# Coarser dependency names for two LayerNorm tiles, and a sigmoid that writes its gate in place, in an eight-core RWKV-and-FFN layer

## The chip, the cores and the metric

The kernel runs on one Trainium2 chip, on all 8 of its cores. Each core takes one of the 8 sequences of the batch and works alone: the program is the same on every core and the cores exchange nothing. The metric is the device time of one execution in microseconds (us), of the slowest core. Before the change it is 4513.76 us, the median of 3 executions (4505.81 to 4514.53).

A core has five engines with a queue of instructions each: TensorE (PE, matrix multiplies; its weight loads are shown apart as PEld), VectorE (DVE), ScalarE (ACT), GpSimd (POOL) and SyncE (SP). Each runs its own instructions in program order, and waits for the others by semaphores.

## The reference, cut to what matters

For a sequence of 4096 tokens with 1024 features:

```python
def _attn(x, ...):                       # RWKV time mixing and channel mixing
    xn = _ln(x); xp = _shift(xn)
    k = (xn * mix_k + xp * (1 - mix_k)) @ Wk
    v = (xn * mix_v + xp * (1 - mix_v)) @ Wv
    r = sigmoid((xn * mix_r + xp * (1 - mix_r)) @ Wr)
    x = x + r * _wkv(k, v, time_decay, time_first) @ Wo   # _wkv: a scan over tokens
    yn = _ln(x); yp = _shift(yn)
    kk = square(relu((0.5 * yn + 0.5 * yp) @ Wfk))        # 1024 -> 4096
    return x + sigmoid(yn @ Wfr) * (kk @ Wfv)             # 4096 -> 1024

def _ffn(x, ...):                        # weights are int codes times group scales
    y = silu(_ln(x) @ dequant(fc1_q, fc1_scales) + fc1_bias)
    return x + 0.5 * (y @ dequant(fc2_q, fc2_scales) + fc2_bias)

x = layernorm(x + _attn(x)); x = layernorm(x + _ffn(x))
```

## The kernel before, in words

Each core works through its 4096 tokens in 8 blocks of 512, numbered h = 0 to 7 (`h0` to `h7` in tags). A block of 512 x 1024 values lies in SBUF in one of two layouts. In the token layout (`x0`, `Q`, `T2`, and the bf16 tiles `ztm` and `zt2`) the tile is 128 x 4096: four groups j = 0 to 3 of 128 tokens, each 1024 features wide. In the feature layout (`TA`, `TB`) it is eight chunks ci = 0 to 7 of 128 features by 512 tokens.

A LayerNorm is done in the token layout. `ln_tile` takes the sum of a group on DVE (L499), its mean (L502, L505), and the sum of squares on ACT with `Square` (L508); the squares themselves are thrown away into `ztm` or `zt2`. `ln_fin` turns the four sums into 1/sqrt with a Ln and an Exp on ACT (L520, L523) and then normalises on DVE, one instruction of 128 x 1024 for each j (L527; in `stage_mid` the same is written out in L910). Below these four instructions are called z0 to z3. `emit_transpose` brings the result to the feature layout: for each chunk ci four 128 x 128 transposes on PE (L550, one for each j) into one of two PSUM banks, and one ACT instruction that reads the bank (L556).

In a block the stages follow each other so:

- `stage_mix_vr`, `stage_attn`: products with Wk, Wv and Wr, eight output chunks `mo` of 8 matmuls each (`kvr_mm`, L620). After each v product DVE runs the two scans, and ACT a Ln and an Exp of the divisor (L688, L692), which give `T2`. After each r product ACT takes the sigmoid (L712) into a small tile `rsg`, and DVE multiplies by `T2` (L715) into slot 24 + mo of the large tile `bigbf`. The r products use the two PSUM banks `psO2` and `psO3` in turn, so r product mo can begin when the sigmoid of mo - 2 has read its bank. The sigmoid of mo is put into the program after the r product of mo + 1 (`sig_fns`), and `rsg` is a single tile, so each sigmoid but the first waits for the multiply before it. Then come the product with Wo (L739, L745), the sums (L753, L757), the second LayerNorm from `Q` into `ztm`, its transposes into `TA`, the shift-and-add into `TB` (L770 to L781) and the product with Wfr (L791, L797).
- `stage_fA`: the 1024 to 4096 product (L847), Relu on ACT (L869), square on DVE (L873), and the 4096 to 1024 product (L815). At its fifth step the first LayerNorm of block h + 1 is put in (`stage_pre`: a load of `x0`, then `ztm`). Its transposes (`stage_tr1`) come after `stage_fA`.
- `stage_mid`: a LayerNorm of `T2` into `zt2` (L910), its transposes into `TB`, and a LayerNorm from `T2` into `Q` (L527).
- `stage_fB`: the second FFN. `stage_tail`: the last LayerNorm and the store.

Block 0 has more to do. All weights come in as f32 or int32, and are made into bf16 scratch copies in HBM while block 0 runs. `pump_pair` puts two cast jobs into the program: a load, a cast on ACT (L344) and on DVE (L349), and a store by a DMA that POOL issues (L354); there are two such pairs after each r product of block 0. The quantised weights are made in `stage_fA` of block 0 (`make_quant`); those of the second product use `zt2` as a scratch tile between two DVE instructions (L459, L464).

Order and waits come from the class `Sched`. Every operation is put down with the names of the buffers that it reads and writes, in the order of the Python code; each engine keeps that order. A reader waits for the last writer of a name, and a writer waits for the last writer and for all readers since. A name is only a string: nothing ties it to a part of a tile. Waits are left out only between two PE instructions; between two instructions of DVE, or of ACT, they stand, as waits for the engine's own semaphore. Before the change the quarters of `ztm` and `zt2` have names of their own, `ztm_0` to `ztm_3` and `zt2_0` to `zt2_3`; `Q` and `T2` have one name each.

Of the kernel before, what the change touches and what calls it, by code (L numbers as in the profile page):

```python
# [8 lines left out]
BF16 = mybir.dt.bfloat16  # L9
# [158 lines left out]
def build_program():  # L168
# [54 lines left out]
    with contextlib.ExitStack() as st:  # L223
# [177 lines left out]
        def make_quant(wname, qh, scr, is_w1, m):  # L401
# [29 lines left out]
            def emit_rest():  # L431
# [14 lines left out]
                for c in range(2):  # L446
                    sl = (2 * m + c) % 4
                    ss = slice(512 * sl, 512 * (sl + 1))
                    cs = slice(512 * c, 512 * (c + 1))
                    qb, sb = f"stq{sl}", f"scbc{c}"  # L450
                    if is_w1:
                        E("vector", lambda e, o=o, c=c, ss=ss, cs=cs: e.scalar_tensor_tensor(
                            out=stb[:, o + 512 * c:o + 512 * (c + 1)],
                            in0=stq[:, ss], scalar=-128.0,
                            in1=scbc[:, cs], op0=OP.add, op1=OP.mult),
                          reads=[qb, sb], writes=[f"stb{par}"],
                          tag=f"su_{wname}{m}d{c}")
                    else:
                        E("vector", lambda e, ss=ss: e.tensor_scalar(  # L459
                            out=zt2[:, ss], in0=stq[:, ss], scalar1=-128.0,  # L460
                            scalar2=0.5, op0=OP.add, op1=OP.mult),
                          reads=[qb], writes=[f"zt2_{sl // 2}"],
                          tag=f"su_{wname}{m}dh{c}")
                        E("vector", lambda e, o=o, c=c, ss=ss, cs=cs: e.tensor_tensor(  # L464
                            out=stb[:, o + 512 * c:o + 512 * (c + 1)],
                            in0=zt2[:, ss], in1=scbc[:, cs], op=OP.mult),
                          reads=[f"zt2_{sl // 2}", sb], writes=[f"stb{par}"],
                          tag=f"su_{wname}{m}d{c}")
# [22 lines left out]
        def bbuf(slot):  # L491
            return f"bg{slot}"

        def ln_tile(tag, j, srcten, srcbuf, sg, dumpten, dumpbuf):
# [16 lines left out]
                bias=snm[:, j:j + 1], accum_out=svs[:, j:j + 1]),  # L511
              reads=[srcbuf], sreads=[bnm],
              writes=[f"{dumpbuf}_{j}" if dumpbuf in ("ztm", "zt2")
                      else dumpbuf, bvs],
              tag=f"{tag}_q{j}")

        def ln_fin(tag, srcten, srcbuf, dstten, dstbuf, sg, post_cb=None):
# [8 lines left out]
            for j in range(TT):  # L526
                E("vector", lambda e, j=j: e.tensor_scalar(  # L527
                    out=dstten[:, 1024 * j:1024 * (j + 1)],
                    in0=srcten[:, 1024 * j:1024 * (j + 1)],
                    scalar1=sm[:, j:j + 1], scalar2=srs[:, j:j + 1],  # L530
                    op0=OP.subtract, op1=OP.mult),
                  reads=[srcbuf], sreads=[bm, brs],
                  writes=[f"{dstbuf}_{j}" if dstbuf in ("ztm", "zt2")
                          else dstbuf],
                  tag=f"{tag}_z{j}")
                if post_cb is not None:
                    post_cb(j)
# [7 lines left out]
        def emit_transpose(tag, srcten, srcbuf, dstten, dstbuf, gv, bv, gname, bname):  # L545
            for ci in range(KT):
                pst = psT0 if ci % 2 == 0 else psT1
                pbn = f"psT{ci % 2}"
                for j in range(TT):
# [3 lines left out]
                        ident_sb[:]),  # L553
                      reads=[f"{srcbuf}_{j}", "ident_sb"], writes=[pbn],
                      tag=f"{tag}_t{ci}_{j}")
                E("scalar", lambda e, ci=ci, pst=pst: e.activation(  # L556
# [71 lines left out]
        def stage_attn(h):  # L628
# [25 lines left out]
            for mo in range(KT):  # L654
# [50 lines left out]
              reads=["s_wo@0", "s_wo@1"], writes=["wsm0"], tag=f"{hh}_ldo0")  # L705
            sig_fns = []
            for mo in range(KT):
                ps, psn = kvr_mm(hh, mo, wsm[1], "wsm1", wsm[2], "wsm2", 16,
                                 f"{hh}_rmm", pool=RPS)

                def mkf(mo=mo, ps=ps, psn=psn):
                    E("scalar", lambda e: e.activation(  # L712
                        out=rsg[:], in_=ps[:], func=AF.Sigmoid),
                      reads=[psn], writes=["rsg"], tag=f"{hh}_sg{mo}")
                    E("vector", lambda e: e.tensor_tensor(  # L715
                        out=bigbf[:, 512 * (24 + mo):512 * (25 + mo)],
                        in0=rsg[:], in1=T2[:, 512 * mo:512 * (mo + 1)],
                        op=OP.mult),
                      reads=["rsg", "T2"], writes=[bbuf(24 + mo)],
                      tag=f"{hh}_gt{mo}")  # L720
# [176 lines left out]
        def stage_mid(h):  # L897
# [11 lines left out]
            for j in range(TT):  # L909
# [133 lines left out]
```

How the kernel before makes its waits and increments, by code:

```python
        def run_stream(eng_name, eng):  # L150
            for it in items:
                if DMA_QUEUES.get(it["stream"], it["stream"]) != eng_name:
                    continue
                for s, v in sorted(it["waits"].items()):
                    eng.wait_ge(sems[s], v)
                inst = it["fn"](eng)
                if it["signals"]:
                    step = 16 if it["stream"] in DMA_QUEUES else 1
                    assert inst is not None, f"item {it['idx']} {it['tag']}"
                    inst.then_inc(sems[it["skey"]], step)
```

## Time and profile before

| | |
|---|---|
| median of 3 executions | 4513.76 us |
| all of them | 4505.81, 4513.76, 4514.53 us |
| the profiled execution | 4505.81 us |
| its span on the slowest core (core 6) | 4504.1 us |
| spans of the eight cores | 4468.0 to 4504.1 us |
| granted TensorE clock, mean of a core | 0.807 to 0.812 of full speed |
| busy on core 6: PE, DVE, ACT, POOL | 66%, 33%, 24%, 4% |

The span is from the first to the last instruction of a core; the execution's time is 1.7 us above it. Busy shares are means over the whole span. No engine is busy all the time, so what counts at each place is which engine waits for which. The granted clock is the TensorE clock that the chip allowed, as a share of full speed; it is 0.5 or 1.0 in a short stretch, so a mean of 0.81 is a mixture.

### The profile page before, as it was taken

What the parts mean: (1) busy time and instruction counts of PE and PEld (TensorE: products, weight loads), DVE (VectorE), ACT (ScalarE), POOL (GpSimd) and SP (SyncE); (2) the same over time, 40 slices, a digit from 0 to 9 for tenths busy, and PEclk for the clock granted to TensorE, in tenths of its full rate; (3) what the DMA queues carried; (4) which work ended last, traced back from release to release, by engine and by line L of the source; (5) the groups of instructions that cost most, each with busy time, mean ns of one, the idle gap of its engine ahead of it and who ended that gap; (6) DMA issues with size and microseconds to landing.
All of it is one profiled execution on the core that took longest, in us unless ns stands there. A gap on an engine that the chain in (4) does not pass through costs nothing.

```text
span 4504.1 us, 40767 instructions; the slowest of 8 cores (4468.0 to 4504.1 us)
## 1 busy us (share of the span) xinstructions
PE 2960.7 (66%) x11611; PEld 1205.4 (27%) x11840; DVE 1471.8 (33%) x2843; ACT 1084.0 (24%) x1670; POOL 169.5 (4%) x292
## 2 busy tenths in 40 slices
PE   1121279978558774868476947796587658774966
PEld 0000022223223321323133313342233223331422
DVE  3221232431642146222632163215411552136121
ACT  1122132213132212221232123131313132212221
POOL 2112201110000000000000000000000000000000
PEclk9555566679879896989788978987798879897988
DMA  6555445543223331324132422333233314341323
GB/s 155 154 176 182 166 136 178 187 133 110 101 89 108 101 131 54 124 87 129 75 106 87 129 91 93 111 115 105 80 117 108 115 54 131 96 150 54 107 92 112
DMA packets 260842, 521.07 MB, mean 116 GB/s; under 512 B 26081, under 2 KB 81633, under 8 KB 250386
## 3 DMA queue, kind: packets, MB, share of 16 engines
q1 hardware_dynamic: 178096, 387.52, 26.5%
q0 software_dynamic: 24192, 79.28, 5.3%
q10 hardware_dynamic: 58338, 51.66, 4.1%
q8 instruction: 103, 1.69, 0.2%
q14 instruction: 113, 0.93, 0.1%
HBM read 457.54 MB, written 60.82 MB: 115 GB/s over the span
## 4 chain that ended last, share of the span: by engine, by line
PE 42%; DMA 21%; DVE 19%; ACT 8%; issue 7%; POOL 1%; DVEq 1%; ACTq 1%; SPq 0%; POOLq 0%
PE psO L815 15%; PE psA L847 9%; PE psB L847 8%; DMA fvb<-s_w 4%; DMA fvb<-s_fv 3%; DMA s_fv<-stb 2%; DVE stB_sum L499 2%; DVE bigbf L587 2%; DMA s_w<-stb 2%; DVE sc_bb L578 2%; PE psO L620 2%; DVE sc_aa L668 2%; DMA stf<-L_attn_Wfk 2%; DVE sc_bb L679 2%; PE psO L797 1%
## 5 line engine op out<-in xcount | busy, mean ns | idle before, releaser
L815 PE MATMUL psO<-fvb,bigbf 128*128 128x512 bf16 x4012 | 1060.0, 397 | 227.2 <-DMA fvb<-s_w 71.2
L815 PEld LDWEIGHTS psO<-fvb,bigbf 128*128 128x128 bf16 x4096 | 393.2, 100 | 839.6 <-issue 458.0
L847 PE MATMUL psB<-TB,fkb 128*128 128x512 bf16 x1999 | 519.2, 402 | 45.7 <-DMA fkb<-s_fk 35.8
L620 PE MATMUL psO<-bigbf,wsm 128*128 128x512 bf16 x993 | 291.9, 455 | 380.8 <-ACT rsg L712 247.6
L847 PE MATMUL psA<-TB,fkb 128*128 128x512 bf16 x2008 | 505.8, 394 | 16.5 <-DMA fkb<-s_fk 8.1
L873 DVE TENSOR_TENSOR bigbf<-bigbf 128x512 bf16<-128x512 bf16 x256 | 108.4, 425 | 676.3 <-ACT bigbf L869 676.3
L940 DVE SCALAR_TENSOR_TENSOR T<-Q,psO 128x512 f32<-128x512 f32 x64 | 44.0, 688 | 854.9 <-PE psO L933 849.1
L847 PEld LDWEIGHTS psB<-TB,fkb 128*128 128x128 bf16 x2048 | 206.4, 102 | 327.8 <-issue 126.4
L550 PE MATMUL psT<-ident_sb,ztm 128*128 128x128 bf16 x512 | 73.8, 290 | 330.3 <-DVE ztm L527 190.6
L620 PE MATMUL psA<-bigbf,wsm 128*128 128x512 bf16 x255 | 97.3, 502 | 294.0 <-DVE sc_ekv L657 90.7
L847 PEld LDWEIGHTS psA<-TB,fkb 128*128 128x128 bf16 x2048 | 204.9, 101 | 284.7 <-issue 73.3
L508 ACT ACTIVATE zt<-T,stB_nm 128x1024 bf16<-128x1024 f32 x64 | 73.5, 1148 | 852.0 <-DVE stB_m L505 852.0
L620 PEld LDWEIGHTS psO<-bigbf,wsm 128*128 128x128 bf16 x1024 | 111.9, 112 | 563.3 <-issue 485.9
L688 ACT ACTIVATE sc_bb<-sc_bb,ce 128x512 f32<-128x512 f32 x64 | 46.2, 721 | 462.9 <-DVE vcb L685 462.9
L344 ACT ACTIVATE stb<-stf 128x1024 bf16<-128x1024 f32 x60 | 62.7, 1054 | 364.3 <-DMA s_fv<-stb 66.5
L869 ACT ACTIVATE bigbf<-psB 128x512 bf16<-128x512 f32 x128 | 76.3, 596 | 299.6 <-PE psB L847 265.4
L925 ACT ACTIVATE bigbf<-psA,vfb 128x512 bf16<-128x512 f32 x128 | 88.0, 687 | 237.1 <-PE psA L847 237.0
L925 ACT ACTIVATE bigbf<-psB,vfb 128x512 bf16<-128x512 f32 x128 | 87.9, 687 | 233.3 <-PE psB L847 233.3
L882 DVE TENSOR_TENSOR sc_ekv<-T,psO 128x512 f32<-128x512 f32 x64 | 44.0, 687 | 305.7 <-PE psO L815 302.9
L739 PE MATMUL psO<-wsm,bigbf 128*128 128x512 bf16 x249 | 102.3, 411 | 62.0 <-DMA wsm<-s_wo 44.2
L869 ACT ACTIVATE bigbf<-psA 128x512 bf16<-128x512 f32 x128 | 76.4, 597 | 270.6 <-PE psA L847 232.5
L550 PEld LDWEIGHTS psT<-ident_sb,ztm 128*128 128x128 bf16 x512 | 44.0, 123 | 362.2 <-issue 360.5
(136 smaller groups left out, 2976.8 us busy)
## 6 DMA issues: line engine op xcount, KB each, us to landing
fkb<-s_fk SPq DMA_DIRECT2D x256, 256.0 KB, 2.8
fvb<-s_fv SPq DMA_DIRECT2D x256, 256.0 KB, 2.7
fkb<-s_w SPq DMA_DIRECT2D x256, 256.0 KB, 2.7
fvb<-s_w SPq DMA_DIRECT2D x256, 256.0 KB, 2.8
stq<-L_ffn_fc_q ACTq DMA_DIRECT2D x128, 256.0 KB, 4.5
x<-xcore SPq DMA_DIRECT2D x8, 2048.0 KB, 10.1
wsm<-s_wk SPq DMA_DIRECT2D x16, 1024.0 KB, 7.1
wsm<-s_wv SPq DMA_DIRECT2D x16, 1024.0 KB, 8.7
```

What stands on the lines that cost most here:

```text
L499: E("vector", lambda e, j=j: e.reduce_sum(out=ssum[:, j:j + 1], in_=srcten[:, 1024 * j:1024 * (j + 1)], axis=AX.X), reads=[srcbuf], writes ...
L550: E("tensor", lambda e, ci=ci, j=j, pst=pst: e.transpose(pst[:, 128 * j:128 * (j + 1)], srcten[:, 1024 * j + 128 * ci:1024 * j + 128 * (ci ...
L578: E("vector", lambda e, ci=ci: e.tensor_tensor(out=sc_bb[:, 1:512], in0=TA[:, 512 * ci + 1:512 * (ci + 1)], in1=TA[:, 512 * ci:512 * (ci + ...
L587: E("vector", lambda e, ci=ci, vm=vm: e.scalar_tensor_tensor(out=bigbf[:, 512 * (slot + ci) + 1:512 * (slot + ci + 1)], in0=sc_bb[:, 1:512 ...
L620: E("tensor", lambda e, mo=mo, k=k, ps=ps, wt=wt: e.matmul(ps[:], wt[:, 1024 * (k % 4) + 128 * mo:1024 * (k % 4) + 128 * (mo + 1)], bigbf[ ...
L668: E("vector", lambda e, mo=mo, ese=ese: e.tensor_tensor_scan(out=sc_aa[:], data0=ew_t[:, ese], data1=sc_ekv[:], initial=vca[:, mo:mo + 1], ...
L739: E("tensor", lambda e, p0=p0, wt=wt, k=k, gsl=gsl: e.matmul(p0[:], bigbf[:, gsl], wt[:, 1024 * (k % 4):1024 * (k % 4) + 512], start=(k == ...
L815: E("tensor", lambda e, mm=mm, j=j, mpar=mpar, sl=sl: e.matmul(psO[j][:], bigbf[:, 512 * mm + 128 * j:512 * mm + 128 * (j + 1)], fvb[:, 10 ...
L847: E("tensor", lambda e, m=m, k=k, ps=ps, par=par: e.matmul(ps[:], fkb[:, 1024 * par + 128 * k:1024 * par + 128 * (k + 1)], TB[:, 512 * k:5 ...
L869: E("scalar", lambda e, ps=ps, m=m: e.activation(out=bigbf[:, 512 * m:512 * (m + 1)], in_=ps[:], func=AF.Relu), reads=[psn], writes=[bbuf( ...
L873: E("vector", lambda e, m=m: e.tensor_tensor(out=bigbf[:, 512 * m:512 * (m + 1)], in0=bigbf[:, 512 * m:512 * (m + 1)], in1=bigbf[:, 512 * ...
L925: E("scalar", lambda e, m=m, ps=ps: e.activation(out=bigbf[:, 512 * m:512 * (m + 1)], in_=ps[:], func=AF.Silu, bias=vfb1[:, m:m + 1]), rea ...
```

## The change

Two things change, and neither changes what is computed.

First, `ztm` and `zt2` get one name each. The normalising instructions, the discarded squares and the scratch use of `zt2` all write the whole name, and the transposes read the whole name.

Second, the tile `rsg` is gone. The sigmoid writes its result straight into its slot of `bigbf`, and the multiply works on that slot in place. Both stand in the program right behind their r product, where they stood one product later before; the list `sig_fns` is gone.

```diff
@@ make_quant
-                          reads=[qb], writes=[f"zt2_{sl // 2}"],
+                          reads=[qb], writes=["zt2"], ...
-                          reads=[f"zt2_{sl // 2}", sb], writes=[f"stb{par}"],
+                          reads=["zt2", sb], writes=[f"stb{par}"],
@@ ln_tile
-              writes=[f"{dumpbuf}_{j}" if dumpbuf in ("ztm", "zt2")
-                      else dumpbuf, bvs],
+              reads=[srcbuf], sreads=[bnm], writes=[dumpbuf, bvs],
@@ ln_fin
-                  writes=[f"{dstbuf}_{j}" if dstbuf in ("ztm", "zt2")
-                          else dstbuf],
+                  reads=[srcbuf], sreads=[bm, brs], writes=[dstbuf],
@@ emit_transpose
-                      reads=[f"{srcbuf}_{j}", "ident_sb"], writes=[pbn],
+                      reads=[srcbuf, "ident_sb"], writes=[pbn], ...
@@ stage_attn
-            sig_fns = []
             for mo in range(KT):
                 ps, psn = kvr_mm(hh, mo, wsm[1], "wsm1", wsm[2], "wsm2", 16,
                                  f"{hh}_rmm", pool=RPS)
-                def mkf(mo=mo, ps=ps, psn=psn):
-                    E("scalar", lambda e: e.activation(
-                        out=rsg[:], in_=ps[:], func=AF.Sigmoid),
-                      reads=[psn], writes=["rsg"], tag=f"{hh}_sg{mo}")
-                    E("vector", lambda e: e.tensor_tensor(
-                        out=bigbf[:, 512 * (24 + mo):512 * (25 + mo)],
-                        in0=rsg[:], in1=T2[:, 512 * mo:512 * (mo + 1)],
-                        op=OP.mult),
-                      reads=["rsg", "T2"], writes=[bbuf(24 + mo)], ...
-                sig_fns.append(mkf)
-                if mo > 0:
-                    sig_fns[mo - 1]()
+                E("scalar", lambda e, mo=mo, ps=ps: e.activation(
+                    out=bigbf[:, 512 * (24 + mo):512 * (25 + mo)], in_=ps[:],
+                    func=AF.Sigmoid),
+                  reads=[psn], writes=[bbuf(24 + mo)], tag=f"{hh}_sg{mo}")
+                E("vector", lambda e, mo=mo: e.tensor_tensor(
+                    out=bigbf[:, 512 * (24 + mo):512 * (25 + mo)],
+                    in0=bigbf[:, 512 * (24 + mo):512 * (25 + mo)],
+                    in1=T2[:, 512 * mo:512 * (mo + 1)], op=OP.mult),
+                  reads=[bbuf(24 + mo), "T2"], writes=[bbuf(24 + mo)], ...
                 if h == 0:
                     pump_pair()
                     pump_pair()
-            sig_fns[KT - 1]()
@@ stage_mid
-                  writes=[f"zt2_{j}"], tag=f"{hh}_z3{j}")
+                  reads=["T2"], sreads=["stBm", "stArs"], writes=["zt2"],
```

What stands in the queues before and after, at three places. The first is DVE at `stage_mid`: z0 to z3 into `zt2` (L910 before, L897 after), then the four of the LayerNorm into `Q`. `sem_vector` is DVE's own semaphore. Before:

```order
L910 TENSOR_SCALAR zt<-T,stB_m,stA_rs 128x1024 [waits sem_scalar,sem_vector]
L910 TENSOR_SCALAR zt<-T,stB_m,stA_rs 128x1024 x3
L527 TENSOR_SCALAR Q<-T,stB_m,stB_rs 128x1024 [waits sem_scalar]
L527 TENSOR_SCALAR Q<-T,stB_m,stB_rs 128x1024 [waits sem_vector] x3
```

After:

```order
L897 TENSOR_SCALAR zt<-T,stB_m,stA_rs 128x1024 [waits sem_scalar,sem_vector]
L897 TENSOR_SCALAR zt<-T,stB_m,stA_rs 128x1024 [waits sem_vector] x3
L523 TENSOR_SCALAR Q<-T,stB_m,stB_rs 128x1024 [waits sem_scalar]
L523 TENSOR_SCALAR Q<-T,stB_m,stB_rs 128x1024 [waits sem_vector] x3
```

z1 to z3 now wait for DVE's own semaphore, in the form that the four instructions into `Q` had before and keep. The same holds for every set that is written to `ztm`.

The second is PE at the same place: the transposes of chunks 0 and 1, and the first of chunk 2, which waits for ACT. Before:

```order
L550 MATMUL psT<-ident_sb,zt 128x128 [waits sem_scalar,sem_vector]
L550 MATMUL psT<-ident_sb,zt 128x128 [waits sem_vector] x3
L550 MATMUL psT<-ident_sb,zt 128x128 [waits sem_scalar]
L550 MATMUL psT<-ident_sb,zt 128x128 x3
```

After:

```order
L544 MATMUL psT<-ident_sb,zt 128x128 [waits sem_scalar,sem_vector]
L544 MATMUL psT<-ident_sb,zt 128x128 x3
L544 MATMUL psT<-ident_sb,zt 128x128 [waits sem_scalar]
L544 MATMUL psT<-ident_sb,zt 128x128 x3
```

Before, each of the four transposes of chunk 0 waits for its own z; after, the first waits for z3 and the others for nothing.

The third is ACT in the r stage of block 0, where sigmoids and casts alternate (L344 and L343 are casts, L338 and L337 loads that ACT issues). Before:

```order
L692 ACTIVATE sc_bb<-sc_bb 128x512 [waits sem_scalar]
L338 DMA stf<-L_attn_Wfk 128x8x128
L344 ACTIVATE stb<-stf 128x1024 [waits sem_d_stf2,sem_d_swo0]
L344 ACTIVATE stb<-stf 128x1024 [waits sem_d_stf0,sem_d_swo1]
L338 DMA stf<-L_attn_Wfk 128x8x128 [waits sem_scalar]
L344 ACTIVATE stb<-stf 128x1024 [waits sem_d_stf1,sem_d_swo0]
L344 ACTIVATE stb<-stf 128x1024 [waits sem_d_stf0,sem_d_swo0,sem_scalar]
L712 ACTIVATE rsg<-psO 128x512 [waits sem_tensor]
```

After:

```order
L685 ACTIVATE sc_bb<-sc_bb 128x512 [waits sem_scalar]
L337 DMA stf<-L_attn_Wfk 128x8x128
L343 ACTIVATE stb<-stf 128x1024 [waits sem_d_stf2,sem_d_swo0]
L343 ACTIVATE stb<-stf 128x1024 [waits sem_d_stf0,sem_d_swo1]
L702 ACTIVATE bigbf<-psO 128x512 [waits sem_tensor]
L337 DMA stf<-L_attn_Wfk 128x8x128 [waits sem_scalar]
L343 ACTIVATE stb<-stf 128x1024 [waits sem_d_stf1,sem_d_swo0]
L343 ACTIVATE stb<-stf 128x1024 [waits sem_d_stf0,sem_d_swo0,sem_scalar]
```

Each sigmoid of block 0 stands one group of cast jobs earlier. In the other blocks the order on ACT and DVE is the same as before; there only the sigmoid's wait for the multiply before it (`sem_vector`) is gone.

## Rows read from the trace of the kernel before

**Rows 1.** The page: the span, and the chain that ended last, by engine.

```profile
span 4504.1 us, 40767 instructions; the slowest of 8 cores (4468.0 to 4504.1 us)
...
PE 42%; DMA 21%; DVE 19%; ACT 8%; issue 7%; POOL 1%; DVEq 1%; ACTq 1%; SPq 0%; POOLq 0%
```

**Rows 2.** Waits: engine, tile, line, whom for: us in total, times, longest.

```profile
PE psO L620 <- ACT rsg L712: 247.6, 13, 31.0
...
PE psT L550 <- DVE ztm L527: 190.6, 36, 53.4
```

**Rows 3.** Timeline, block 4's second LayerNorm: start us, us, engine, line, operation [idle before].

```profile
2745.98 2.98 DVE L527 TENSOR_SCALAR ztm<-Q,stB_m,stB_rs 128x1024 bf16<-128x1024 f32 x4 [3.41 <-ACT stB_rs L523]
2746.94 0.27 PE L550 MATMUL psT<-ident_sb,ztm 128*128 128x128 bf16 x1 [13.03 <-DVE ztm L527]
...
2749.11 0.69 PE L550 MATMUL psT<-ident_sb,ztm 128*128 128x128 bf16 x5 [0.46 <-DVE ztm L527]
2749.47 1.45 ACT L556 ACTIVATE TA<-psT,vb,vg 128x512 bf16<-128x512 bf16 x2 [3.67 <-PE psT L550]
...
2755.08 0.63 PE L797 MATMUL psO<-wsm,TA 128*128 128x512 bf16 x1 [0.22 <-issue]
```

**Rows 4.** Timeline, `stage_mid` of block 3: the sets into `zt2` and into `Q`.

```profile
2460.45 2.98 DVE L910 TENSOR_SCALAR zt<-T,stB_m,stA_rs 128x1024 bf16<-128x1024 f32 x4 [8.08 <-ACT stA_rs L906]
...
2463.57 0.71 PE L550 MATMUL psT<-ident_sb,zt 128*128 128x128 bf16 x5 [0.46 <-DVE zt L910]
...
2470.79 3.58 DVE L527 TENSOR_SCALAR Q<-T,stB_m,stB_rs 128x1024 f32<-128x1024 f32 x4 [7.36 <-ACT stB_rs L523]
```

**Rows 5.** Groups by line and shape: the normalising instructions: count, busy us, mean ns.

```profile
L527 DVE TENSOR_SCALAR Q<-T,stB_m,stB_rs 128x1024 f32<-128x1024 f32 x64 | 52.0, 813 | 91.4 <-ACT stB_rs L523 86.2
...
L910 DVE TENSOR_SCALAR zt<-T,stB_m,stA_rs 128x1024 bf16<-128x1024 f32 x32 | 23.8, 808 | 60.3 <-ACT stA_rs L906 60.3
```

**Rows 6.** Timeline, block 5's first LayerNorm inside `stage_fA` of block 4.

```profile
2795.57 2.98 DVE L527 TENSOR_SCALAR ztm<-x,stA_m,stA_rs 128x1024 bf16<-128x1024 f32 x4 [3.41 <-ACT stA_rs L523]
...
2798.47 0.76 DVE L873 TENSOR_TENSOR bigbf<-bigbf 128x512 bf16<-128x512 bf16 x2
2799.03 1.86 PE L815 MATMUL psO<-fvb,bigbf 128*128 128x512 bf16 x4 [6.43 <-DVE bigbf L873]
```

**Rows 7.** Timeline, PE in block 0 after the same instructions of block 1 (at 668).

```profile
673.85 1.89 PE L815 MATMUL psO<-fvb,bigbf 128*128 128x512 bf16 x4
```

**Rows 8.** Tile `zt2` (printed `zt`): who waited, in the dequantising stage.

```profile
  DMA s_w<-stb: 57.6, 27
```

**Rows 9.** Timeline, the r stage of block 4.

```profile
2703.61 12.90 PE L620 MATMUL psO<-bigbf,wsm 128*128 128x512 bf16 x47 [21.32 <-ACT rsg L712]
...
2704.42 0.60 ACT L712 ACTIVATE rsg<-psO 128x512 bf16<-128x512 f32 x1 [0.96 <-DVE bigbf L715]
...
2707.33 0.60 ACT L712 ACTIVATE rsg<-psO 128x512 bf16<-128x512 f32 x1 [2.31 <-PE psO L620]
```

**Rows 10.** Line L712 in block 0: sigmoids, first and last start; PE's wait for them.

```profile
L712 ACT ACTIVATE rsg<-psO x8: 579/580/597, 379.3 to 517.1; 128x512 bf16<-128x512 f32 x8
...
  PE psO L620: 105.7, 6
```

**Rows 11.** Timeline, DVE at the end of block 0's r stage.

```profile
521.88 0.69 DVE L349 CAST stb<-stf 128x1024 bf16<-128x1024 f32 x1 [7.68 <-DMA s_fv<-stb]
...
522.49 0.68 DVE L715 TENSOR_TENSOR bigbf<-rsg,T 128x512 bf16<-128x512 bf16 x1
...
524.01 0.69 DVE L753 TENSOR_TENSOR Q<-x,psO 128x512 f32<-128x512 f32 x1 [0.84 <-PE psO L739]
```

**Rows 12.** Stretches: start:end, length, PE busy (count), granted clock, DMA share, GB/s.

```profile
2746.90:2756.00 9.10, 5.92 (x35) 0.50 0.01 3
2756.00:2770.00 14.00, 13.95 (x65) 0.99 0.00 1
...
2469.50:2473.00 3.50, 3.45 (x9) 0.51 0.00 0
```

More of the change, by code:

```diff
@@ L236, in build_program @@
         sc_bb = T("sc_bb", [128, 1024], F32)
-        rsg = T("rsg", [128, 512], BF16)
         wsm = [T(f"wsm{i}", [128, 4096], BF16) for i in range(3)]
@@ L461, in emit_rest @@
                             scalar2=0.5, op0=OP.add, op1=OP.mult),
-                          reads=[qb], writes=[f"zt2_{sl // 2}"],
-                          tag=f"su_{wname}{m}dh{c}")
+                          reads=[qb], writes=["zt2"], tag=f"su_{wname}{m}dh{c}")
                         E("vector", lambda e, o=o, c=c, ss=ss, cs=cs: e.tensor_tensor(
@@ L511, in ln_tile @@
                 bias=snm[:, j:j + 1], accum_out=svs[:, j:j + 1]),
-              reads=[srcbuf], sreads=[bnm],
-              writes=[f"{dumpbuf}_{j}" if dumpbuf in ("ztm", "zt2")
-                      else dumpbuf, bvs],
+              reads=[srcbuf], sreads=[bnm], writes=[dumpbuf, bvs],
               tag=f"{tag}_q{j}")
@@ L531, in ln_fin @@
                     op0=OP.subtract, op1=OP.mult),
-                  reads=[srcbuf], sreads=[bm, brs],
-                  writes=[f"{dstbuf}_{j}" if dstbuf in ("ztm", "zt2")
-                          else dstbuf],
+                  reads=[srcbuf], sreads=[bm, brs], writes=[dstbuf],
                   tag=f"{tag}_z{j}")
@@ L553, in emit_transpose @@
                         ident_sb[:]),
-                      reads=[f"{srcbuf}_{j}", "ident_sb"], writes=[pbn],
-                      tag=f"{tag}_t{ci}_{j}")
+                      reads=[srcbuf, "ident_sb"], writes=[pbn], tag=f"{tag}_t{ci}_{j}")
                 E("scalar", lambda e, ci=ci, pst=pst: e.activation(
@@ L709, in stage_attn @@
                                  f"{hh}_rmm", pool=RPS)
-                def mkf(mo=mo, ps=ps, psn=psn):
-                    E("scalar", lambda e: e.activation(
-                        out=rsg[:], in_=ps[:], func=AF.Sigmoid),
-                      reads=[psn], writes=["rsg"], tag=f"{hh}_sg{mo}")
-                    E("vector", lambda e: e.tensor_tensor(
-                        out=bigbf[:, 512 * (24 + mo):512 * (25 + mo)],
-                        in0=rsg[:], in1=T2[:, 512 * mo:512 * (mo + 1)],
-                        op=OP.mult),
-                      reads=["rsg", "T2"], writes=[bbuf(24 + mo)],
-                      tag=f"{hh}_gt{mo}")
-                sig_fns.append(mkf)
-                if mo > 0:
-                    sig_fns[mo - 1]()
+                E("scalar", lambda e, mo=mo, ps=ps: e.activation(
[6 more added lines that the diff above has]
+                    in1=T2[:, 512 * mo:512 * (mo + 1)], op=OP.mult),
+                  reads=[bbuf(24 + mo), "T2"], writes=[bbuf(24 + mo)],
+                  tag=f"{hh}_gt{mo}")
                 if h == 0:
@@ L914, in stage_mid @@
                     op0=OP.subtract, op1=OP.mult),
-                  reads=["T2"], sreads=["stBm", "stArs"],
-                  writes=[f"zt2_{j}"], tag=f"{hh}_z3{j}")
+                  reads=["T2"], sreads=["stBm", "stArs"], writes=["zt2"],
+                  tag=f"{hh}_z3{j}")
             emit_transpose(f"{hh}_tr3", zt2, "zt2", TB, "TB", vg3, vb3,
```

## The prediction, made before the changed kernel was run

> **What bounds the kernel now.** I read the page first. Its chain of waits [rows 1] is spread over PE 42%, DMA 21%, DVE 19% and ACT 8%: no engine bounds the kernel alone, and what an edit is worth has to be read at its own place. The change touches two kinds of place, so I looked next at the list of waits for those lines. PE waits 190.6 us for the normalising instructions of `ztm`, and 247.6 us for the sigmoid [rows 2]. Both sums look large, and neither tells what the change does with them; the timelines do.
>
> At a LayerNorm in front of its transposes the path is a single thread. In block 4 DVE starts z0 at 2745.98 after waiting for ACT, PE has been idle for 13.03 us, ACT reads the first bank at 2749.47 after 3.67 us of idleness, and the next product starts at 2755.08 behind the transposes [rows 3]. Nothing else runs beside this, so a delay there delays all that follows. `stage_mid` shows the same picture [rows 4].
>
> In the r stage PE waits once, for 21.32 us, for the first sigmoid, and then runs 47 matmuls in one piece of 12.90 us [rows 9]. So the long wait is for the sigmoid of mo = 0, which ACT holds behind the Exp of the last scan chunk.
>
> **The sum, term by term.** It is made against the profiled execution, 4505.81 us (span 4504.1 us [rows 1] and 1.7 us around it), which is 8 us below the median of 4513.76. I add the sum to the median, since that is what a new series is compared with.
>
> *z1 to z3 wait for their own engine.* The set without such waits takes 2.98 us for four instructions of 0.81 us, so they start (2.98 - 0.81)/3 = 0.72 us apart: each begins before the one ahead has ended. The set into `Q`, which has the wait already, takes 3.58 us with instructions of 0.813 against 0.808 us: (3.58 - 0.81)/3 = 0.92 us apart [rows 4, 5]. The type written differs (f32 for bf16), but not the duration, so I put the whole difference, 3.58 - 2.98 = 0.60 us, down to the waits. It costs 0 if it came from the type, 0.60 us a set if from the waits; I take 0.60. (The Trainium skill, "VectorE: DVE Perf Modes", section "The DRAIN you can't avoid", says of chained copies with and without a semaphore after each that "the semaphore costs nothing extra here". Its copies would put this term at 0. The two sets in the trace, 0.72 against 0.92 us apart, speak against it here [rows 4].)
>
> *The transposes of chunk 0 bunch up.* Before, three of the four are done while z1 to z3 run, and after z3 come one of chunk 0 and four of chunk 1: five in 0.71 us, or 0.11 us apart if the last takes 0.27 [rows 3, 4]. After, all four of chunk 0 come behind z3, so the bank is full 3 x 0.11 = 0.33 us later, and ACT, which has been idle for it, starts that much later. From there the chain of banks goes on as before.
>
> *How often.* The second LayerNorm and `stage_mid` have both terms, in each of the 8 blocks: 16 x (0.60 + 0.33) = 14.9 us. The first LayerNorm of block h + 1 lies inside `stage_fA`, and its transposes come much later, when z3 has long ended. But the squares of `bigbf` stand behind z3 on DVE, and PE has been waiting 6.43 us for them [rows 6]: the 0.60 us count there too. In block 0 the same place has no such wait: PE goes on at 673.85 without idling [rows 7], since ACT and the loads hold that stage. That leaves blocks 1 to 6: 6 x 0.60 = 3.6 us. The first transposes of all, in the head of block 0, stand in front of matmuls that wait for cast weights: 0.
>
> *The dequantising stage.* In the second half of `stage_fA` of block 0 the first DVE instruction of every second job now waits for the last of the job before it: 16 times 0.2 us, 3.2 us if all of it showed. DVE waits 57.6 us there for stores of finished weights [rows 8], which cover it. If that cover were gone it would cost 3.2; I take 0.
>
> *The sigmoid, blocks 1 to 7.* The sigmoid of mo = 1 no longer waits 0.96 us for the multiply. Its bank is wanted by the r product of mo = 3, and PE is then still in that of mo = 2: it started at 2703.61, and its sigmoid can start only at 2707.33, after 2.31 us of ACT idleness for PE [rows 9]. The old sigmoid had ended at 2705.02. From then on ACT waits for PE in each step. So the wait that goes was covered by PE. Bounds: 0, and 7 x 0.96 = 6.7 us gained if PE did follow it. I take 0. The multiply does the same work from another tile: 0.
>
> *The sigmoid, block 0.* Each one moves ahead of a group of two ACT casts and two DVE casts. The last multiply (522.49) now stands in front of the cast at 521.88, and the first sum at 524.01 could start when that cast ends, about 1.4 us earlier [rows 11]. The casts after it wait for loads and stores, so most of this is given back. Bounds: 0 to 1.4 us gained. I take 0.7. The sigmoid cannot hold up a cast: PE has filled its bank long before, as it waits for the sigmoid and not the other way round [rows 10].
>
> *The clock.* At both kinds of place PE runs at the lower level, 0.50 (1.2 GHz), through the transposes and into the product behind them; it changes to 0.99 (2.4 GHz) at about 2756.0, some 0.9 us into the product, or 3.5 us into it in the other place [rows 12]. The change alters what PE does before: the three lone transposes go. If the rise stays where it is in time while the work moves 0.93 us later, half of that comes back in each place: 16 x 0.47 = 7.5 us gained. If it is tied to the first transpose, which moves by 2.17 + 0.60 = 2.77 us (2.17 from 2746.94 to 2749.11 [rows 3]), the work meets the lower level for 2.77 - 0.93 = 1.84 us more, and 0.92 us are lost in each: 14.7 us. I take 0 between them, as the dense transposes keep their distance from the product.
>
> Sum: 14.9 + 3.6 + 0 + 0 - 0.7 + 0 = 17.8 us. Forecast: 4513.8 + 17.8 = **4532 us**, 0.4% slower. Own range: 4524 (clock at its gain) to 4539 (dequantising in full and part of the clock).
>
> **The rivals.**
>
> *The wait on one's own engine is free.* Then only the bunched transposes are left: 16 x 0.33 = 5.3 us, less 0.7: 4518 us, no change that can be told. For it speaks that the two sets that I compare differ in type as well. Against it: their durations are the same to 1%, and only the spacing differs. This is what the skill's sentence on semaphores gives. 9%.
>
> *The clock rises later.* The mechanism above, with the rise tied to the first transpose: 17.8 + 14.7 = 32.5, 4546 us. For it speaks that the rise comes in or close behind the transposes, so their pattern can matter. Against it: the three that go are lone ones, 0.27 us in every 0.72. 13%.
>
> *The sigmoid pays, above all in block 0.* PE waits there 105.7 us for six sigmoids, and they start (517.1 - 379.3)/7 = 19.7 us apart [rows 10]. If this stage is paced by the ring of sigmoid, bank and product, taking each one a group of casts earlier shortens it by one step, 19.7 us; with the 6.7 us of the other blocks the change gains 26.4 and loses 18.5: 4513.8 - 7.9 = 4506 us, not slower. It decides if a cast ever waits for a sigmoid or multiply. Against it: the casts around 521.88 wait for their stores [rows 11], so DMA paces them. 5%.
>
> *Half of it shows.* The stage takes part of the sigmoid's gain and the clock its 7.5 us: 18.5 - 1.4 - 7.5 - 3 = 6.6 us, 4520 us, no change. 7%.
>
> **How the numbers follow.** A difference under about 0.2% (9 us) cannot be told from none with this kernel. Forecast 66% (all of it slower by more), clock 13% (slower), own-engine wait free 9% and half of it 7% (same), sigmoid 5%. Of the last, 4506 lies near the edge: I give it all to faster. 0.05 faster, 0.16 same, 0.79 slower. The range: from 4518, the free wait, to 4546, the late clock.
>
> **What would show it.** Right: the sets into `ztm` and `zt2` take 3.58 us in place of 2.98; PE shows no lone transposes, but a run of eight about 0.15 us behind z3; ACT's first read comes 4.42 us after z0's start in place of 3.49 (2745.98 to 2749.47 [rows 3]); PE's wait for the squares in `stage_fA` goes from 6.43 to 7.0 us; the r stage of blocks 1 to 7 keeps one wait of 21.3 us and one piece of about 12.9 us. Wrong: sets that still take 2.98 us; a clock that rises later behind the transposes than 0.9 and 3.5 us; casts in block 0 that end much earlier; or a PE wait in `stage_fA` that doesn't grow.

## The result

| | before | after |
|---|---|---|
| undisturbed executions | 5: 4505.81 to 4522.8 us | 6: 4525.19 to 4536.94 us |
| their median | 4514.5 us | 4529.9 us |
| median of all 12 executions | 4669.64 us | 4609.13 us |
| the profiled execution | 4505.81 us | 4533.03 us |

The ratio of undisturbed executions is 1.0035, 95% interval 1.0020 to 1.0051: the change makes the kernel 0.35% slower. In the other 6 executions of after, cores of one die or of both ran at a lower granted clock and took up to 6.4% longer; 7 of before were up to 6.5% longer, as the same kernel is in later series at a lower clock; all ratios below leave such executions out.

The page of the kernel after, on its slowest core (core 4), looks as in [rows 1]. The shares of the chain are the same, and the span is longer:

```profile
span 4531.5 us, 40942 instructions; the slowest of 8 cores (4491.3 to 4531.5 us)
...
PE 42%; DMA 21%; DVE 19%; ACT 8%; issue 7%; DVEq 1%; POOL 1%; ACTq 1%; SPq 0%; POOLq 0%
```

The list of waits (us in all, times, longest) names both places. PE waits for `ztm` 9 times in place of 36 [rows 2], once a set and not four times, and yet 14 us longer.

```profile
PE psO L613 <- ACT bigbf L702: 229.7, 13, 21.8
...
PE psT L544 <- DVE ztm L523: 204.7, 9, 55.7
```

The timeline of block 4's second LayerNorm answers to [rows 3]:

```profile
2756.36 3.58 DVE L523 TENSOR_SCALAR ztm<-Q,stB_m,stB_rs 128x1024 bf16<-128x1024 f32 x4 [3.42 <-ACT stB_rs L519]
...
2760.08 1.01 PE L544 MATMUL psT<-ident_sb,ztm 128*128 128x128 bf16 x8 [15.79 <-DVE ztm L523]
2760.76 1.45 ACT L549 ACTIVATE TA<-psT,vb,vg 128x512 bf16<-128x512 bf16 x2 [4.58 <-PE psT L544]
...
2765.94 0.63 PE L778 MATMUL psO<-wsm,TA 128*128 128x512 bf16 x1
```

The set into `ztm` takes 3.58 us in place of 2.98. PE runs eight transposes in one piece, and the first starts 0.14 us behind z3. ACT reads the first bank 4.40 us after z0 starts (2756.36 to 2760.76) in place of 3.49, and from there the next product is 5.18 us away. `stage_mid` of block 3 gives the same numbers, and answers to [rows 4]:

```profile
2468.80 3.58 DVE L897 TENSOR_SCALAR zt<-T,stB_m,stA_rs 128x1024 bf16<-128x1024 f32 x4 [8.09 <-ACT stA_rs L893]
...
2473.20 1.45 ACT L549 ACTIVATE TB<-psT,vb,vg 128x512 bf16<-128x512 bf16 x2 [4.58 <-PE psT L544]
```

Line L897 by itself, to set beside the L910 row of [rows 5]: 32 instructions, and the middle one of the three durations (shortest, median, longest) is 812 ns, against a mean of 808 before. Each instruction takes as long as before, to 1%; only the distance between them has grown.

```profile
L897 DVE TENSOR_SCALAR zt<-T,stB_m,stA_rs x32: 811/812/815, 1025.8 to 4371.5; 128x1024 bf16<-128x1024 f32 x32
```

Block 5's first LayerNorm inside `stage_fA` of block 4, answering to [rows 6]: the multiply into `bigbf` starts 3.49 us after z0 (2808.30 to 2811.79) in place of 2.90 (2795.57 to 2798.47), and PE waits 7.67 us for it in place of 6.43. That is 1.24 us more on another core, of which the 0.59 us are what all cores show: in the median of blocks 2 to 7's first LayerNorms PE goes on 4.05 us after z0 starts in place of 3.46.

```profile
2808.30 3.57 DVE L523 TENSOR_SCALAR ztm<-x,stA_m,stA_rs 128x1024 bf16<-128x1024 f32 x4 [3.41 <-ACT stA_rs L519]
...
2811.79 0.75 DVE L860 TENSOR_TENSOR bigbf<-bigbf 128x512 bf16<-128x512 bf16 x2
...
2812.36 1.87 PE L802 MATMUL psO<-fvb,bigbf 128*128 128x512 bf16 x4 [7.67 <-DVE bigbf L860]
```

The r stage of block 4 is the counterpart of [rows 9]: PE still waits once, 21.03 us. The two first sigmoids now follow each other without the 0.96 us between them, and the third waits 2.92 us for PE in place of 2.31. The freed wait has turned into a longer wait for PE. Over all cores and blocks 1 to 7 the time from the first sigmoid of the stage to the eighth is 13.53 us before, 13.45 after and 13.52 with the sigmoid's half alone (means, standard error 0.07).

```profile
2712.99 1.09 ACT L702 ACTIVATE bigbf<-psO 128x512 bf16<-128x512 f32 x2
2713.74 2.72 PE L613 MATMUL psO<-bigbf,wsm 128*128 128x512 bf16 x6 [21.03 <-ACT bigbf L702]
...
2716.99 0.60 ACT L702 ACTIVATE bigbf<-psO 128x512 bf16<-128x512 f32 x1 [2.92 <-PE psO L613]
```

Block 0, against [rows 10] and [rows 11]: the eight sigmoids start at 368.0 to 503.8, where before it was 379.3 to 517.1, and PE waits 84.8 us for them in place of 105.7. The first sum (`Q<-x,psO`) now stands right behind a cast, which waits 7.77 us for a store.

```profile
L702 ACT ACTIVATE bigbf<-psO x8: 578/579/597, 368.0 to 503.8; 128x512 bf16<-128x512 f32 x8
...
  PE psO L613: 84.8, 6
...
530.01 0.69 DVE L348 CAST stb<-stf 128x1024 bf16<-128x1024 f32 x1 [7.77 <-DMA s_fv<-stb]
530.62 0.68 DVE L740 TENSOR_TENSOR Q<-x,psO 128x512 f32<-128x512 f32 x1
```

Over the eight cores the first sigmoid comes at 361.5 us in the median (before 376.0), but the first sum at 523.0 (before 522.9). All 14 us are given back, as far as a standard error of 1.4 to 1.9 us between the cores can tell.

The clock in block 4, in the form of [rows 12] (stretch, length, PE busy, granted clock, DMA share, GB/s): 0.50 to 1.3 us into the product and 1.00 from 1.7 us on. Before, it rose some 0.9 us after the row at 2755.08 [rows 3, 12]. That row is of L797, though, the second matmul of a pair whose first, L791, has no row; the product began one matmul, some 0.43 us, sooner, so the two rises lie about equally far into it.

```profile
2760.00:2767.20 7.20, 5.58 (x35) 0.50 0.00 0
2767.60:2780.00 12.40, 12.40 (x59) 1.00 0.00 0
```

One place of one core doesn't settle it. So I read these stretches in all 8 cores and all blocks of each profile: medians in us, and for the last two columns means with a standard error of about 0.04 and 0.07, since the clock varies. The third column ends at the table load that stands on ACT in front of the first Silu, the fourth at the first sigmoid that reads the product.

| kernel | z0 to ACT's first read | z0 to the multiply in `stage_fA` | `stage_mid`: product to table load | second LayerNorm: product to sigmoid |
|---|---|---|---|---|
| before | 3.49 | 2.90 | 3.42 | 6.06 |
| after | 4.40 | 3.49 | 3.23 | 6.24 |
| names only | 4.40 | 3.49 | 3.23 | 6.31 |
| sigmoid only | 3.49 | 2.90 | 3.40 | 6.06 |
| own waits only | 4.09 | 3.49 | 3.27 | 6.32 |
| bunching only | 3.81 | 2.90 | 3.36, 3.32 | 6.37, 5.98 |

The first column reads the same, to 0.01 us, in `stage_mid` and at the second LayerNorm. From the first read to the product it is 5.18 or 5.19 us in every kernel. Bunching only was profiled twice, the first time read on four cores alone (cores 0 to 3), where the error of the last column is 0.12.

Two comparisons bear on the clock. At these places own waits only and names only differ in the transposes alone (three lone ones, or a run of eight), and read alike in both columns: the lone transposes don't matter to it. And the four profiles with waits on DVE's own engine in the sets (the three here and the repeat below) reach the table load in `stage_mid` some 0.2 us sooner than before, but the sigmoid at the second LayerNorm some 0.2 us later.

### The profile page after: what moved, and what is told of

The parts are those of the page before. It is cut to its first block, busy times and chain, and to the rows that moved or that the text cites. A ratio compares the mean times of both kernels' runs of the same rounds, so it can differ in the third digit from the quotient of the medians.

```text
span 4531.5 us, 40942 instructions; the slowest of 8 cores (4491.3 to 4531.5 us)
## 1 busy us (share of the span) xinstructions
PE 2975.4 (66%) x11840; PEld 1208.3 (27%) x11840; DVE 1478.6 (33%) x2843; ACT 1082.9 (24%) x1670; POOL 169.5 (4%) x292
## 4 chain that ended last, share of the span: by engine, by line
PE 42%; DMA 21%; DVE 19%; ACT 8%; issue 7%; DVEq 1%; POOL 1%; ACTq 1%; SPq 0%; POOLq 0%
PE psO L802 15%; PE psA L834 9%; PE psB L834 8%; DMA fvb<-s_w 4%; DMA fvb<-s_fv 3%; DVE stB_sum L497 2%; DVE bigbf L580 2%; DMA s_fv<-stb 2%; DVE sc_bb L571 2%; PE psO L613 2%; DVE sc_aa L661 2%; DMA stf<-L_attn_Wfk 2%; DVE sc_bb L672 2%; PE psT L544 1%; PE psA L434 1%
## 5 line engine op out<-in xcount | busy, mean ns | idle before, releaser
L802 PE MATMUL psO<-fvb,bigbf 128*128 128x512 bf16 x4096 | 1072.3, 397 | 227.6 <-DMA fvb<-s_w 74.5
L834 PE MATMUL psA<-TB,fkb 128*128 128x512 bf16 x2048 | 515.0, 397 | 13.7 <-DMA fkb<-s_w 6.7
L343 ACT ACTIVATE stb<-stf 128x1024 bf16<-128x1024 f32 x60 | 62.7, 1054 | 376.6 <-DMA s_fv<-stb 69.6
```

The source lines that it names most:

```text
L802: E("tensor", lambda e, mm=mm, j=j, mpar=mpar, sl=sl: e.matmul(psO[j][:], bigbf[:, 512 * mm + 128 * j:512 * mm + 128 * (j + 1)], fvb[:, 10 ...
L834: E("tensor", lambda e, m=m, k=k, ps=ps, par=par: e.matmul(ps[:], fkb[:, 1024 * par + 128 * k:1024 * par + 128 * (k + 1)], TB[:, 512 * k:5 ...
```

## The experiments

Ratios are to the kernel before, with 95% intervals. Each diff is against the kernel before unless it says otherwise.

**The two halves of the change.** The names alone: the lines of the change that name `ztm` and `zt2`, and `rsg` as before.

```diff
-                      reads=[f"{srcbuf}_{j}", "ident_sb"], writes=[pbn],
+                      reads=[srcbuf, "ident_sb"], writes=[pbn],
...
-                  writes=[f"zt2_{j}"], tag=f"{hh}_z3{j}")
+                  writes=["zt2"], tag=f"{hh}_z3{j}")
```

> The kernel before with the coarse names of ztm and zt2 alone; rsg and the old order of sigmoids stay. Theory A (the names are the whole loss: 0.60 us for the waits on the own engine and 0.33 us for the bunched transposes at 16 places, and 0.60 us at 6 more): +18.5 us, ratio 1.0041; sets of four in 3.58 us, transposes in a run of eight. Theory B (the loss comes from the sigmoid's half: the new place of the tiles in SBUF after rsg is gone, or the order in block 0): ratio 1.000, though the sets look as in A. Theory C (waits on the own engine are free): +5.3 us, 1.0012, and sets of 2.98 us.

Measured: 1.0060 (1.0036 to 1.0085). The names carry the whole loss. The point lies above the whole change's, but the intervals overlap.

The sigmoid alone: straight into its slot and one product earlier, with `ztm` and `zt2` named in quarters.

```diff
-                        out=rsg[:], in_=ps[:], func=AF.Sigmoid),
-                      reads=[psn], writes=["rsg"], tag=f"{hh}_sg{mo}")
+                    out=bigbf[:, 512 * (24 + mo):512 * (25 + mo)], in_=ps[:],
+                    func=AF.Sigmoid),
+                  reads=[psn], writes=[bbuf(24 + mo)], tag=f"{hh}_sg{mo}")
```

> The kernel before with the sigmoid's half alone: rsg gone, the sigmoid into bigbf, the multiply in place, both one product earlier; fine names of ztm and zt2 stay. Theory A: -0.7 us, within -7.4 to 0, ratio 0.9998; in blocks 1 to 7 PE's wait in the r stage stays at 21.3 us. Theory B: +16 us, 1.0035, and stages that have no coarse name in them (from the second FFN to the next sigmoid) longer by about 1 us a block.

Measured: 1.0001 (0.9990 to 1.0012), the narrowest interval of all. This half neither gains nor costs anything above 0.1%, some 5 us; the 0.7 us of the forecast can't be told from 0. In its trace the r stage of block 4 shows why: the wait between the sigmoids is gone, and the third waits 3.33 us for PE.

```profile
2700.27 1.08 ACT L708 ACTIVATE bigbf<-psO 128x512 bf16<-128x512 f32 x2
2701.01 12.64 PE L619 MATMUL psO<-bigbf,wsm 128*128 128x512 bf16 x47 [21.79 <-ACT bigbf L708]
...
2704.68 0.60 ACT L708 ACTIVATE bigbf<-psO 128x512 bf16<-128x512 f32 x1 [3.33 <-PE psO L619]
```

**The two terms of the names.** The waits on DVE itself, without the bunching: each normalising instruction also writes a second, common name, which ties them to each other, while each transpose reads its own quarter.

```diff
+                  writes=([f"{dstbuf}_{j}", f"{dstbuf}_all"]
+                          if dstbuf in ("ztm", "zt2") else [dstbuf]),
...
-                  writes=[f"zt2_{j}"], tag=f"{hh}_z3{j}")
+                  writes=[f"zt2_{j}", "zt2_all"], tag=f"{hh}_z3{j}")
```

> The kernel before with one extra name that only the normalising instructions into ztm and zt2 write, so z1 to z3 wait for their own engine and each transpose still waits for its own z. Theory A: 22 x 0.60 = 13.2 us, ratio 1.0029; sets of 3.58 us; lone transposes 0.92 us apart. Theory C: 0. Theory B: 0.

Measured: 1.0039 (1.0023 to 1.0055). In `stage_mid` of block 3:

```profile
2461.34 3.57 DVE L910 TENSOR_SCALAR zt<-T,stB_m,stA_rs 128x1024 bf16<-128x1024 f32 x4 [8.08 <-ACT stA_rs L906]
...
2463.22 0.27 PE L550 MATMUL psT<-ident_sb,zt 128*128 128x128 bf16 x1 [0.66 <-DVE zt L910]
...
2465.06 0.71 PE L550 MATMUL psT<-ident_sb,zt 128*128 128x128 bf16 x5 [0.66 <-DVE zt L910]
2465.42 1.45 ACT L556 ACTIVATE TB<-psT,vb,vg 128x512 bf16<-128x512 bf16 x2 [4.26 <-PE psT L550]
```

The lone transposes are there and the set takes 3.57 us. The data and the type are those of before, so the 0.60 us are the price of three waits on the own engine, 0.20 us each. ACT's first read comes at 4.08 us (2461.34 to 2465.42).

The bunching alone: each transpose reads all four quarters, and the normalising instructions write one each.

```diff
-                      reads=[f"{srcbuf}_{j}", "ident_sb"], writes=[pbn],
+                      reads=[f"{srcbuf}_{i}" for i in range(4)] + ["ident_sb"],
+                      writes=[pbn],
```

> The kernel before with each transpose reading all four quarter names, so the transposes wait for z3 and z1 to z3 do not wait for their own engine. Theory A: 16 x 0.33 = 5.3 us, ratio 1.0012; sets of 2.98 us and a run of eight transposes behind them; ACT's first read 3.82 us after z0 starts, in place of 3.49. If the clock rises later because the lone transposes are gone, up to 16 x 0.92 us more, 20 us or 1.0044.

> The kernel with the bunched transposes alone once more, since its interval was too wide (0.9964 to 1.005). Theory A: 5.3 us less what the clock gives back (about 0.2 us in each stage_mid, 1.6 us), ratio 1.0008 to 1.0012; ACT's first read 3.81 us after z0's start. Late clock: 1.004.

Measured: 1.0007 (0.9964 to 1.0050), and again on another chip 1.0020 (0.9985 to 1.0055). By time both are inconclusive: the effect looked for, 0.12%, is smaller than half of either interval. The second one's trace settles the local size, in `stage_mid` of block 3:

```profile
2456.29 2.98 DVE L910 TENSOR_SCALAR zt<-T,stB_m,stA_rs 128x1024 bf16<-128x1024 f32 x4 [8.09 <-ACT stA_rs L906]
...
2459.41 1.01 PE L550 MATMUL psT<-ident_sb,zt 128*128 128x128 bf16 x8 [4.67 <-DVE zt L910]
2460.10 1.45 ACT L556 ACTIVATE TB<-psT,vb,vg 128x512 bf16<-128x512 bf16 x2 [3.99 <-PE psT L550]
```

The set is back at 2.98 us, the eight transposes stand in one piece, and the first read comes at 3.81 us: 0.32 us above 3.49. Own waits 0.60 and bunching 0.32 make 0.92, and both together show 0.91.

**The other way round.** If a wait on the own engine costs 0.2 us, splitting names that are still whole should gain. On top of the sigmoid-only kernel, `Q` and `T2` get a name for each quarter everywhere, by a helper:

```diff
+        def qn(name, j):
+            return f"{name}_{j}" if name in ("ztm", "zt2", "Q", "T2") else name
...
-                axis=AX.X), reads=[srcbuf], writes=[bsum], tag=f"{tag}_s{j}")
+                axis=AX.X), reads=[qn(srcbuf, j)], writes=[bsum], tag=f"{tag}_s{j}")
...
-                      reads=["x0", ppn], writes=["Q"], tag=f"{hh}_u{j}{hi}")
+                      reads=["x0", ppn], writes=[f"Q_{j}"], tag=f"{hh}_u{j}{hi}")
...
-                      reads=["Q", f"psO{j}"], writes=["T2"],
+                      reads=[f"Q_{j}", f"psO{j}"], writes=[f"T2_{j}"],
```

> The other way round: the sigmoid's half of the change, fine names of ztm and zt2, and quarter names for Q and T2 too (Q_0 to Q_3, T2_0 to T2_3). Theory A says that names cost time wherever a chain of DVE and ACT runs through them. In the wo stage DVE idles 1.44 us a group for the squares of the group before (three groups, two of them surely on the path), in the sums after stage_fA 0.83 us three times, and the set into Q of the tail has three waits of 0.2 us: per block 2.9 to 4.3 + 2.5 + 0.6 = 6.0 to 7.4 us, in 8 blocks 48 to 59 us: ratio 0.987 to 0.990. Rival: these waits are covered by PE or DMA: ratio 0.999 to 1.000.

Measured: 0.9825 (0.9777 to 0.9874), 4447.78 us. This version beats both kernels; the point lies beyond the 0.987 to 0.990 that I expected, and the interval just reaches it. The next two take one of the names back to whole (the lines that name it alone change with the helper, and are left out here).

```diff
@@ Q split only, against Q and T2 split
-            return f"{name}_{j}" if name in ("ztm", "zt2", "Q", "T2") else name
+            return f"{name}_{j}" if name in ("ztm", "zt2", "Q") else name
@@ T2 split only, against Q and T2 split
-            return f"{name}_{j}" if name in ("ztm", "zt2", "Q", "T2") else name
+            return f"{name}_{j}" if name in ("ztm", "zt2", "T2") else name
```

> The same with quarter names for Q alone (T2 has one name). Theory A: the part of Q, 2.9 to 4.3 + 0.6 us a block, 28 to 39 us, ratio 0.991 to 0.994. But the sums write T2 as well, which the set and the squares of this stage do not read, so the T2 name should not hold them. Rival (covered): 1.000.

> The same with quarter names for T2 alone (Q has one name). Theory A: the three idle stretches of 0.83 us in the sums after stage_fA go, 2.5 us a block, 20 us, ratio 0.9956. Rival (covered): 1.000.

Measured: `Q` alone 0.9916 (0.9894 to 0.9938), as expected; `T2` alone 0.9931 (0.9876 to 0.9986), at a wide interval. Their gains of 0.84% and 0.69% add to 1.53%, against 1.75% for both; the difference lies within the intervals.

DVE's timeline in the wo stage of block 4 shows what the split of `Q` removes. Before:

```profile
2737.05 0.14 DVE L505 TENSOR_SCALAR stB_m<-stB_sum 128x1 f32<-128x1 f32 x1
2738.63 0.69 DVE L753 TENSOR_TENSOR Q<-x,psO 128x512 f32<-128x512 f32 x1 [1.44 <-ACT ztm L508]
```

With `Q` and `T2` split:

```profile
2708.29 0.14 DVE L507 TENSOR_SCALAR stB_m<-stB_sum 128x1 f32<-128x1 f32 x1
2708.36 0.69 DVE L747 TENSOR_TENSOR Q<-x,psO 128x512 f32<-128x512 f32 x1
```

With one name for `Q`, the sum of the next quarter waits 1.44 us for ACT's pass over the quarter ahead. Two other waits of this stage, of 1.45 us, are put down to PE, though its banks were long full: the same wait with another semaphore of the pair named. A group takes 5.38 us before and 3.85 us here (2708.36 to the next at 2712.21).

At the end of `stage_fB` and in `stage_tail` of block 3, before:

```profile
2600.31 3.07 DVE L940 SCALAR_TENSOR_TENSOR T<-Q,psO 128x512 f32<-128x512 f32 x4 [23.19 <-PE psO L933]
...
2613.42 3.58 DVE L527 TENSOR_SCALAR Q<-T,stB_m,stB_rs 128x1024 f32<-128x1024 f32 x4 [3.41 <-ACT stB_rs L523]
```

With both split:

```profile
2578.54 2.48 DVE L934 SCALAR_TENSOR_TENSOR T<-Q,psO 128x512 f32<-128x512 f32 x4 [22.45 <-PE psO L927]
...
2590.87 2.98 DVE L528 TENSOR_SCALAR Q<-T,stB_m,stB_rs 128x1024 f32<-128x1024 f32 x4 [3.42 <-ACT stB_rs L524]
```

The set into `Q` writes f32 and falls from 3.58 to 2.98 us when its waits go. In the changed kernel the sets that write bf16 rise from 2.98 to 3.58 when theirs come. The type has no part in it. The four sums lose 0.59 us for the same reason. From the start of these sums to the first sigmoid of the next block, the median over all cores falls from 102.33 to 100.81 us: 1.5 us a block, where my expectation had 0.6. The four sums in the middle of `stage_fB` lose another 0.59. In the wo stage the stretch from the first sum to z0 falls from 23.48 to 19.25 us, and at the end of `stage_fA` the stretch from the fifth of its eight sums to z0 of `stage_mid` falls from 21.76 to 19.58. Together that is 4.2 + 2.2 + 1.5 + 0.6 = 8.5 us a block, or 60 to 68 us in 7 or 8 blocks, 1.3 to 1.5%, which lies inside the measured interval.

**The change again, and its names on the faster kernel.** The changed kernel once more on a third chip, unaltered:

> The changed kernel once more, on a chip and in rounds of its own. Theory A with what the stages have shown since (0.91 us more before the read at 16 places, 0.59 us at 6, 0.2 us given back by the clock in 8 of them): 14.6 + 3.5 - 1.6 = 16.5 us, ratio 1.0037. Theory B (placement or order): the same total, so this run cannot tell A from B; it narrows the size.

Measured: 1.0049 (1.0022 to 1.0077). In its trace the columns of the table read 4.41, 3.49, 3.25 and 6.26.

And `ztm` and `zt2` with whole names, where `Q` and `T2` are split:

```diff
@@ against Q and T2 split
-            return f"{name}_{j}" if name in ("ztm", "zt2", "Q", "T2") else name
+            return f"{name}_{j}" if name in ("Q", "T2") else name
...
-                      reads=[f"{srcbuf}_{j}", "ident_sb"], writes=[pbn],
+                      reads=[srcbuf, "ident_sb"], writes=[pbn],
```

> The kernel with quarter names for Q and T2 (0.9825 of the kernel before), but with the coarse names of ztm and zt2. Theory A: these waits lie on the single path behind the statistics, whatever stands in front: the same 16.5 us, so 0.9825 + 0.0037 = 0.986 of the kernel before. Rival: once Q and T2 no longer hold the chain, the coarse names cost nothing: 0.9825.

Measured: 0.9888 (0.9866 to 0.9911), against 0.9825 with the quarters. In its trace z0 to ACT's first read is 4.41 us and z0 to the multiply 3.49, as in the changed kernel, so the delays are there. By time, the two ratios lie 0.0063 apart, and their intervals together give 0.0054: that the whole names cost nothing once the others are split is unlikely, but only just outside the noise. The cost looks larger here than in the original kernel, 0.63% for 0.35%, but the two ratios come from different chips and the interval of 0.9825 is 1% wide.

## Why the prediction came out as it did

**The sum was right.** Forecast 17.8 us; undisturbed executions show 4529.9 - 4514.5 = 15.4 us, and 4529.9 us where 4532 was forecast. Its two main terms were right in mechanism and in size. That it came so close is in part luck, since the small terms were set to 0 or taken by halves and the measurement can't resolve them.

**The step that failed** is "I add the sum to the median, since that is what a new series is compared with". The median of the whole new series is 4609.13 us for after, outside my range of 4518 to 4546, and 4669.64 us for before, where I had started from 4513.76: twelve executions of the kernel before lie between 4505.81 and 4808.77 us. The three times that I started from hardly differ (4505.81 to 4514.53), and I took their kind for the only one. The spread of a longer series is the term that the range had at nothing, without a reason. It is far larger than the change, so the sum itself has to be read against the undisturbed executions.

**z1 to z3 wait for their own engine: right.** 0.60 us a set, shown by the own-waits kernel, which keeps the type and the transposes. The rival "the wait on one's own engine is free" is refuted, by that kernel's 1.0039 and by the `Q` set going the other way. What the Trainium skill ("VectorE: DVE Perf Modes", section "The DRAIN you can't avoid") says of its chained copies, that the semaphore costs nothing extra, doesn't hold for these instructions: 0.92 against 0.72 us apart.

**The bunching: right in size.** 0.32 us for 0.33, by the trace. By time it is not shown.

**How often: right.** 16 x 0.91 = 14.6 us in the places of [rows 3, 4], and 6 x 0.59 = 3.5 us in those of [rows 6]. Both are traced lengths times a count; that every one of them reaches the end is argued from the sum.

**The clock: the taken 0 was near.** In `stage_mid` the product reaches the table load for its first Silu 0.19 us sooner in the changed kernel and in the names-only one: part of the delay comes back, 8 x 0.2 = 1.6 us. My bound was 0.47 in each place. At the second LayerNorm the changed kernel seems to lose as much, 6.24 against 6.06 us; the two profiles of bunching only lie 0.39 us apart there, so this is not settled. The rival "the clock rises later", 0.92 us lost in each place, is refuted at both: no kernel with bunched transposes loses more than 0.31. The 0.9 us from the product to the rise in one place of one core [rows 12] was no good guide: over all cores and blocks the rise comes 2.7 us into the product there and 3.4 us in `stage_mid`.

So the traces give 14.6 + 3.5 - 1.6 = 16.5 us, a ratio of 1.0037, and 18.1 us or 1.0040 if the second LayerNorm does lose 0.2 us in each block. The measured 1.0035 and 1.0049 agree with either.

**The sigmoid, blocks 1 to 7: right.** 0 by the sigmoid-only run; the freed 0.96 us became a wait for PE. **Block 0: the sigmoids moved and nothing came of it.** They do stand 14 us ahead, but the casts do not: two ACT casts by the end of this stage start at 504.9 and 514.8 us before, and at 504.2 and 513.8 with the sigmoid's half alone (medians of the eight cores). The rival needed the ring of sigmoid, bank and product to pace the stage, at 19.7 us a step. But no cast of this stage is held up by a sigmoid or a multiply. Before each ACT cast that is held up here, from 340 to 530 us, ACT waits for a load or for a store (us in all, times), after:

```profile
L343 ACT ACTIVATE stb<-stf x21: 1039/1056/1057, 342.1 to 524.3; 128x1024 bf16<-128x1024 f32 x21
  DMA s_fv<-stb: 66.4, 8
  DMA stf<-L_attn_Wfv: 47.7, 4
  DMA stf<-L_attn_Wfk: 21.6, 4
  DMA s_fk<-stb: 13.0, 3
```

So DMA paces the casts, the casts pace the stage, and moving the sigmoids ahead of them gains nothing by the first sum. The 0.7 us that I took is not visible.

**The dequantising stage: 0 taken, and nothing speaks against it.** No run took it apart, but the traces bound it. In block 0 the stretch from the multiply behind block 1's first LayerNorm to z0 of `stage_mid` takes 346.1, 349.9 and 348.6 us with whole names (after, its repeat, names only), and 350.8, 346.2, 346.4 and 347.7 us with quarter names (before, sigmoid only, own waits only, bunching only again); these are means over the cores with errors of 0.8 to 2.5 us. The full 3.2 us would hardly hide in that.

Left open: the time of the bunching by itself, whether the clock takes 0.2 us at the second LayerNorm, and a stretch from the first four sums of `stage_fB` to the next sigmoid, which is 0.35 to 1.35 us longer (medians) in every other profile with `T2` whole than in that of before. The sigmoid-only kernel shows the 1.35 and is not slower, so it is a trait of the one profile of before, the fastest of its executions.

## What to carry to other kernels

Where a scheduler derives waits from names, a name that covers a whole tile makes instructions on one engine wait for each other and keeps the next engine from starting on the finished part. Look for it where engines alternate on the path that ends last: there 0.2 us a wait adds up, and splitting two more names gained 1.75%. A wait that another engine covers is worth nothing, however long it is. And a range for a time needs a term for the spread of a longer series, which three agreeing times don't show.

## What the runs showed of the hardware

An instruction on DVE that waits for the one ahead of it on DVE starts later by 0.20 us: 128x1024 ones of 0.81 us stand 0.92 us apart in place of 0.72, and four 128x512 sums of 0.69 us take 3.07 us in place of 2.48. Without the wait an instruction starts before the one ahead has ended, by 0.09 us. Both hold for f32 and bf16 outputs alike. And three lone transposes ahead of the dense ones don't bring the rise of TensorE's clock forward: with them (own waits only) and without them (names only) the work behind the product's start takes 3.27 and 3.23 us in `stage_mid`, and 6.32 and 6.31 us at the second LayerNorm.
